# Output norm moved into the last feed-forward, output built in DRAM by accumulating stores, and the stage after the dense attention rearranged

**Profiler page.** How to read it: one execution, slowest core, us unless ns; L and a number is a source line. 1 busy time by engine, 2 the same in 40 slices (tenths; PEclk the granted TensorE clock), 3 DMA queues, 4 the chain that set the end, 5 groups by cost and what they waited for, 6 DMA issues and landing times. The chain is left out here.

```text
span 2715.4 us, 29865 instructions; the slowest of 8 cores (2698.8 to 2715.4 us)
## 1 busy us (share of the span) xinstructions
PE 2186.6 (81%) x9921; PEld 861.0 (32%) x10120; DVE 1003.7 (37%) x1367; ACT 1122.0 (41%) x1260; POOL 164.3 (6%) x167
## 2 busy tenths in 40 slices
PE   4899999999856337887899899987886999999820
PEld 1322222222222113332344344433332444444300
DVE  2223332323214656654423222146555223221155
ACT  3577879888922214554222022025564121111120
POOL 2000000000002430000000000000000000000000
PEclk9999999999978759998999999998998999999965
DMA  8000000000051150000244644320000443444315
GB/s 116 8 9 9 1 9 9 9 1 1 1 155 62 45 110 1 1 1 16 48 77 70 105 70 78 68 68 1 1 1 16 78 74 65 74 72 75 54 48 199
DMA packets 46785, 129.43 MB, mean 48 GB/s; under 512 B 11168, under 2 KB 15520, under 8 KB 44720
## 3 DMA queue, kind: packets, MB, share of 16 engines
q0 software_dynamic: 28656, 89.47, 20.1%
q1 hardware_dynamic: 17984, 38.04, 4.0%
HBM read 200.11 MB, written 16.78 MB: 80 GB/s over the span
## 5 line engine op out<-in xcount | busy, mean ns | idle before, releaser
L753 ACT ACTIVATE PTbuf<-psD,negb 128x1024 bf16<-128x1024 f32 x512 | 547.9, 1117 | 95.8 <-PE psD L636 94.9
L1567 PE MATMUL psF<-xhat,w1b 128*128 128x512 bf16 x1378 | 333.6, 382 | 30.2 <-DMA w1b<-w1t 13.8
L1587 PE MATMUL psF<-Gbuf,w2b 128*128 128x512 bf16 x1379 | 312.2, 387 | 18.4 <-DMA w2b<-w2t 16.9
L1571 PE MATMUL psF<-xhat,w1b 128*128 128x512 bf16 x1320 | 315.3, 379 | 1.3
L1695 DVE SCALAR_TENSOR_TENSOR Gbuf<-psF,s_b1i,gel 128x512 bf16<-128x512 f32 (+1 forms) x176 | 132.1, 751 | 478.0 <-ACT gel L1634 462.2
L1634 ACT ACTIVATE gel<-psF,s_b1i 128x512 bf16<-128x512 f32 x168 | 115.4, 687 | 466.5 <-PE psF L1571 466.5
L652 PE MATMUL psD<-PTbuf,vTM 128*128 128x512 bf16 x982 | 293.6, 388 | 5.0 <-issue 3.8
L636 PE MATMUL psD<-x_res 64*128 64x512 bf16 x1024 | 201.8, 388 | 25.5 <-ACT PTbuf L753 16.8
L1567 PEld LDWEIGHTS psF<-xhat,w1b 128*128 128x128 bf16 x1408 | 137.4, 98 | 201.1 <-issue 43.0
L1587 PEld LDWEIGHTS psF<-Gbuf,w2b 128*128 128x128 bf16 x1408 | 139.5, 99 | 190.8 <-issue 30.9
L1571 PEld LDWEIGHTS psF<-xhat,w1b 128*128 128x128 bf16 x1344 | 131.4, 98 | 158.8 <-issue 0.3
(11 more groups left out here) (234 smaller groups left out, 2212.4 us busy)
## 6 DMA issues: line engine op xcount, KB each, us to landing
w1b<-w1t POOLq DMA_DIRECT2D x84, 512.0 KB, 5.1
w2b<-w2t POOLq DMA_DIRECT2D x32, 704.0 KB, 6.8
x_res<-xq SPq DMA_DIRECT2D x4, 2048.0 KB, 27.0
xsave<-x_res SPq DMA_DIRECT2D x4, 2048.0 KB, 7.5
xo<-xsave SPq DMA_DIRECT2D x4, 2048.0 KB, 12.1
yT<-tmpo SPq DMA_DIRECT2D x4, 2048.0 KB, 7.7
wkvA<-wkvh POOLq DMA_DIRECT2D x6, 1024.0 KB, 21.6
x_res<-xq POOLq DMA_DIRECT2D x4, 1024.0 KB, 30.2
```

Source lines behind the costliest of these rows:

```text
L753: sc.activation(pt[:, sl:sl + 2, :], pb[:, 2 * (gi % 2):2 * (gi % 2) + 2, :], AF.Exp, bias=negb[:, gi // 16:gi // 16 + 1], scale=0.125).th ...
L1567: mm = pe.matmul(pb[:, sg, :], w1b[:, jp, ci, 0:128], xh[:, ci, o:o + QB], start=(ci == 0), stop=(ci == 7))
L1571: mm = pe.matmul(pb[:, 2 + sg, :], w1b[:, jp, ci, 128:256], xh[:, ci, o:o + QB], start=(ci == 0), stop=(ci == 7))
L1587: mm = pe.matmul(pb[:, bank, :], w2b[:, fp, j, :], G[:, j, o:o + QB], start=(j == 0), stop=(j == NJ - 1))
```

**Starting point.**

| what | value |
|---|---|
| time, median of 3 runs | 2731.86 us |
| profiled execution: time / span of its slowest core | 2716.91 us / 2715.4 us |
| PE / ACT / DVE / POOL busy | 2186.6 (81%) / 1122.0 (41%) / 1003.7 (37%) / 164.3 us (6%) |
| feed-forward matmul 128x512 (L1567, L1587), mean busy | 382, 387 ns |
| `x_res<-xq`, 2048 KB, issue to landing | 27.0 us |
| `yT<-tmpo`, 2048 KB, issue to landing | 7.7 us |
| `wkvA<-wkvh`, 1024 KB, issue to landing | 21.6 us |

**Task.**

```python
# one sequence, x: [2048, 1024] float32; ln() subtracts the mean, divides by sqrt(var + 1e-5)
a = dense_attention(ln(x))            # 16 heads of 64, all keys
x = x + ln(a @ proj_w.T + proj_b)     # "A" norm
z = ln(x)                             # "H" norm
for l in range(2):
    z = z + local_attention(shift(z) @ wqkv[l]) @ wo[l]      # 8 heads, window 512
    h = ln(shift(z)) * lg + lb
    u, g = split(h @ w1[l] + b1[l])   # 2 x 2730 wide
    z = z + (u * gelu(g)) @ w2[l] + b2[l]
out = x + ln(z)                       # "O" norm; x is the residual from before the layers
```

**Change tried.**

- The projection's weights are loaded in float32 during the last head pair of dense attention, and VectorE subtracts from each row its mean there, so that the projection's output has mean zero and the A norm needs no sum and no subtraction; the mean of the input x that the first norm left is used for the H norm in the same way. Its statistics need only sums of squares.
- `dense_post_phase` works by single output tiles, without GpSimd's arithmetic. The x blocks are loaded one after the other; the weights of the first local attention are loaded in this stage (before: in the next one).
- The residual less its mean is stored straight to the output `yT` in place of `xsave`; the mean goes to `mx`.
- `out_phase` is gone. In the second half of the last feed-forward, blocks 0 and 1 get their statistics and normalisation between the w1 tiles, and blocks 2 and 3 their sums between the w2 tiles; what is left of them follows. Each normalised tile of 128 x 512 (256 KB) is added to `yT` in DRAM by an accumulating DMA on GpSimd's queue, 32 in all (`yadd`).
- In the first feed-forward the three loads of the next local attention's weights move from the start of the second half to its w1 tiles 6, 10 and 14. All large tiles are cut from one SBUF arena.

```diff
-    b.xsave = ap(nc.dram_tensor("xsave", [4, 128, DC, QB], F32, kind="Internal"))
+    b.mx = ap(nc.dram_tensor("mx", [128, NT], BF16, kind="Internal"))
...
+            if blk == 28:
+                sp.wait_ge(S("qk_mm").h, S("qk_mm").at((7, 7)))
+                sp.dma_start(out=b.wPf, in_=b.projP[:, :, :]).then_inc(S("ld_wp").h, S("ld_wp").tick("wp", 16))
...
+    def centre_vector(ve, c):
+        if c == 0:
+            ve.wait_ge(S("ld_wp").h, S("ld_wp").at("wp"))
+            ve.wait_ge(S("av_mm").h, S("av_mm").at(12 * 16 - 1))
+        ve.reduce_sum(b.wsum[:, c:c + 1], b.wPf[:, c, :], axis=AX.X).then_inc(S("wp_c").h, S("wp_c").tick((c, 0)))
+        ve.wait_ge(S("wp_c").h, S("wp_c").at((c, 0)))
+        ve.tensor_scalar(b.wsum[:, c:c + 1], b.wsum[:, c:c + 1], -1.0 / 1024, None, ALU.mult).then_inc(
+            S("wp_c").h, S("wp_c").tick((c, 1)))
+        ve.wait_ge(S("wp_c").h, S("wp_c").at((c, 1)))
+        ve.tensor_scalar(wP[:, c, :], b.wPf[:, c, :], b.wsum[:, c:c + 1], None, ALU.add).then_inc(
+            S("wp_c").h, S("wp_c").tick((c, 2)))
...
@@ dense_post_phase @@
     def gpsimd(gp):
-        gp.dma_start(out=wP[:], in_=b.projP[:, :, :]).then_inc(S("ld_wp").h, S("ld_wp").tick("wp", 16))
-        for i in range(5):
-            if i < 4:
-                gp.wait_ge(S("att_nrm").h, S("att_nrm").at(i))
-                gp.wait_ge(S("ld_x%d" % i).h, S("ld_x%d" % i).at(i))
-                gp.tensor_tensor(xr(i, VC, 8), xr(i, VC, 8), attb[:, i % 2, VC:8, :], ALU.add).then_inc(
-                    S("x_attp").h, S("x_attp").tick(("p", i)))
-            if i >= 1:
-                q = i - 1
-                gp.wait_ge(S("rstd").h, S("rstd").at(("H", q)))
-                gp.wait_ge(S("st_xs%d" % q).h, S("st_xs%d" % q).at(q))
-                gp.tensor_tensor(xr(q, VC, 8), xr(q, VC, 8), bc(b.stm[:, q * QB:(q + 1) * QB], 8 - VC),
-                                 ALU.subtract).then_inc(S("xp_sub").h, S("xp_sub").tick(q))
-                gp.wait_ge(S("xp_sub").h, S("xp_sub").at(q))
-                gp.tensor_tensor(xr(q, VC, 8), xr(q, VC, 8), bc(b.str_[:, q * QB:(q + 1) * QB], 8 - VC),
-                                 ALU.mult).then_inc(S("x_newp").h, S("x_newp").tick(("p", q)))
+        gp.wait_ge(S("ld_x2").h, S("ld_x2").at(2))
+        extra(gp, 0)
+        extra(gp, 1)
+        extra(gp, 2)
     def sync(sp):
-        for qb in range(NQB):
-            w = S("ld_x%d" % qb)
-            sp.dma_start(out=xr(qb, 0, 8), in_=b.xq[qb]).then_inc(w.h, w.tick(qb, 16))
-        for qb in range(NQB):
-            sp.wait_ge(S("x_att").h, S("x_att").at(("v", qb)))
-            sp.wait_ge(S("x_attp").h, S("x_attp").at(("p", qb)))
-            sp.dma_start(out=b.xsave[qb], in_=xr(qb, 0, 8)).then_inc(S("st_xs%d" % qb).h, S("st_xs%d" % qb).tick(qb, 16))
+        for q in range(NQB):
+            w = S("ld_x%d" % q)
+            if q:
+                sp.wait_ge(S("ld_x%d" % (q - 1)).h, S("ld_x%d" % (q - 1)).at(q - 1))
+            sp.dma_start(out=xr(q, 0, 8), in_=b.xq[q]).then_inc(w.h, w.tick(q, 16))
+        sp.dma_start(out=b.mx, in_=b.stm[:]).then_inc(S("st_mx").h, S("st_mx").tick("mx", 16))
+        for q in range(NQB):
+            s0, s1 = S("st_xs%d" % q), S("st_xt%d" % q)
+            sp.wait_ge(S("x_att").h, S("x_att").at((q, 0)))
+            sp.dma_start(out=rearr(b.yT)[:, 0:4, q * QB:(q + 1) * QB], in_=xr(q, 0, 4)).then_inc(s0.h, s0.tick(q, 16))
+            sp.wait_ge(S("x_att").h, S("x_att").at((q, 1)))
+            sp.dma_start(out=rearr(b.yT)[:, 4:8, q * QB:(q + 1) * QB], in_=xr(q, 4, 8)).then_inc(s1.h, s1.tick(q, 16))
+        sp.wait_ge(S("st_mx").h, S("st_mx").at("mx"))
...
+    def att_tensor(pe, q):
+        if q >= 2:
+            pe.wait_ge(S("lnvar").h, S("lnvar").at(("A", q - 2)))
+        for c in range(8):
+            pe.wait_ge(S("sq_a").h, S("sq_a").at(8 * q + c))
+            mm = pe.matmul(pb[:, 4 + q % 2, :], b.c_on[:], psqA[:, c, :], start=(c == 0), stop=(c == 7))
+        mm.then_inc(S("sumsq").h, S("sumsq").tick(("A", q)))
+    def h2_tensor(pe, q):
+        if q >= 2:
+            pe.wait_ge(S("lnvar").h, S("lnvar").at(("H", q - 2)))
+        elif q == 0:
             pe.wait_ge(S("bpe").h, S("bpe").at("all"))
+        for c in range(8):
+            pe.wait_ge(S("sq").h, S("sq").at(("H", q, c // 4)))
+            mm = pe.matmul(pb[:, 6 + q % 2, :], b.c_on[:], psqH[:, c, :], start=(c == 0), stop=(c == 7))
+        mm.then_inc(S("sumsq").h, S("sumsq").tick(("H", q)))
...
+    def sub_vector(ve, q):
+        ve.wait_ge(S("ld_x%d" % q).h, S("ld_x%d" % q).at(q))
+        ve.tensor_tensor(xr(q, 0, 8), xr(q, 0, 8), mean_x(q, 8), ALU.subtract).then_inc(
+            S("x_sub").h, S("x_sub").tick(q))
+    def att_vector(ve, q, h):
+        at = attb[:, q % 2, 4 * h:4 * h + 4, :]
+        ve.wait_ge(S("rstd").h, S("rstd").at(("A", q)))
+        ve.tensor_tensor(at, at, bc(b.st2r[:], 4), ALU.mult).then_inc(S("att_nrm").h, S("att_nrm").tick((q, h)))
+        ve.wait_ge(S("att_nrm").h, S("att_nrm").at((q, h)))
+        ve.wait_ge(S("x_sub").h, S("x_sub").at(q))
+        ve.tensor_tensor(xr(q, 4 * h, 4 * h + 4), xr(q, 4 * h, 4 * h + 4), at, ALU.add).then_inc(
+            S("x_att").h, S("x_att").tick((q, h)))
+    def scale_vector(ve, q):
+        ve.wait_ge(S("rstd").h, S("rstd").at(("H", q)))
+        ve.wait_ge(S("st_xs%d" % q).h, S("st_xs%d" % q).at(q))
+        ve.tensor_tensor(xr(q, 0, 4), xr(q, 0, 4), rstd_x(q, 4), ALU.mult).then_inc(S("x_new").h, S("x_new").tick((q, 0)))
+        ve.wait_ge(S("st_xt%d" % q).h, S("st_xt%d" % q).at(q))
+        ve.tensor_tensor(xr(q, 4, 8), xr(q, 4, 8), rstd_x(q, 4), ALU.mult).then_inc(
+            S("x_new").h, S("x_new").tick((q, 1)))
...
+        for q in range(NQB):
+            for f in range(8):
+                n = q * 8 + f
+                ve.wait_ge(S("att_ev").h, S("att_ev").at(n))
+                if f == 0 and q:
+                    ve.wait_ge(S("sumsq").h, S("sumsq").at(("A", q - 1)))
+                ve.tensor_tensor(psqA[:, f, :], attb[:, q % 2, f, :], attb[:, q % 2, f, :], ALU.mult).then_inc(
+                    S("sq_a").h, S("sq_a").tick(n))
+                if f == 0:
+                    sub_vector(ve, q)
+                if f in (2, 3) and q:
+                    att_vector(ve, q - 1, f - 2)
+                if f == 5 and q >= 2:
+                    scale_vector(ve, q - 2)
+        att_vector(ve, 3, 0)
+        att_vector(ve, 3, 1)
+        scale_vector(ve, 2)
+        scale_vector(ve, 3)
...
@@ dense_post_phase, tensor @@
+        for q in range(NQB):
+            for f in range(8):
+                proj_tensor(pe, q, f)
+                if f == 0 and q:
+                    att_tensor(pe, q - 1)
+                if f == 2 and q >= 2:
+                    h2_tensor(pe, q - 2)
+        att_tensor(pe, 3)
...
@@ inner_ffn_phase @@
-            if hf and extra is not None:
-                extra(gp)
             for j in range(NJ):
                 jp = j % 2
+                if hf and extra is not None and j in (6, 10, 14):
+                    extra(gp, (j - 6) // 4)
...
+                if hf and last is not None and 13 <= j < 21:
+                    yadd(gp, 0, j - 13)
...
+                if hf and last is not None:
+                    yadd(gp, 1, f)
+        if last is not None:
+            for q in range(2, NQB):
+                for c in range(8):
+                    yadd(gp, q, c)
+            gp.wait_ge(S("st_y").h, S("st_y").at("all"))
+            gp.nop()
+    def yadd(gp, q, c):
+        gp.wait_ge(S("x_new").h, S("x_new").at((q, c // 2)))
+        gp.dma_start(out=rearr(b.yT)[:, c:c + 1, q * QB:(q + 1) * QB], in_=xq(q, c, c + 1),
+                     accum_op=ALU.add).then_inc(S("st_y").h, S("st_y").tick("all", 16))
...
+    def osums_tensor(pe, q, c):
+        k = ("O", q)
+        bank = osum_bank(q)
+        if c == 0 and q == 1:
+            pe.wait_ge(S("var").h, S("var").at(("O", 0)))
+        if q >= 2:
+            pe.wait_ge(S("cast").h, S("cast").at(("O", q, c)))
+            pe.wait_ge(S("sq").h, S("sq").at(("O", q, c)))
+        elif c % 2 == 0:
+            pe.wait_ge(S("cast").h, S("cast").at(("O", q, c // 2)))
+            pe.wait_ge(S("sq").h, S("sq").at(("O", q, c // 2)))
+        sqv = sq4[q - 2][:, c % 4, :] if q >= 2 else psq(c)
+        pe.matmul(pb[:, bank, :], b.c_on[:], ocast(q, c, c + 1)[:, 0, :], start=(c == 0), stop=(c == 7)).then_inc(
+            S("sumx").h, S("sumx").tick(k))
+        pe.matmul(pb[:, bank + 1, :], b.c_on[:], sqv, start=(c == 0), stop=(c == 7)).then_inc(
+            S("sumsq").h, S("sumsq").tick(k))
+        S("sumsq").after[("O", q, c)] = S("sumsq").n
...
+                if hf and last is not None and j in (4, 13):
+                    for c in range(8):
+                        osums_tensor(pe, j // 9, c)
             for f in range(8):
                 for sg in range(2):
                     w2_tensor(pe, hf, f, sg)
```

(161 more changed lines are left out.)

320 lines of the change are left out of this document (88 added, 232 removed).

**Predicted.** Two stretches, after dense attention and at the end, were taken to bound the kernel where the change acts, TensorE setting the pace in neither; 2732 - 125 - 77 - 8 = 2522 us, predicted as 2520 us, between 2465 and 2585 us.

**Outcome.** Run time went down by 8.0%.

The changed kernel takes 2507.05 us (median of 4) against 2723.84 us before (median of 4): a ratio of 0.9197, 95% interval 0.9144 to 0.9251, so 217 us less. One of the four executions of the changed kernel, and some of most kernels here, the kernel before too, were disturbed and slower, and they are left out of the ratios and of all that follows; the other three took 2503.2, 2505.87 and 2508.23 us.

A forecast was written before the change was run, and what follows sets the result against it.

The forecast's parts named there:

- The sum: Whole kernel: start value less the gains of middle, end and first feed-forward, 2732 - 125 - 77 - 8 = 2522 us.
- The middle: Between dense attention and first local attention: some 235 us become 110 us with VectorE setting the pace, a gain of 125.
- the 80 + 30 us: Between dense and local attention: VectorE's four blocks take 80 us, last block's chain and the attention's start about 30 more.
- The change hides both weight loads.: After dense attention: TensorE's waits for the projection's weights, 22.8 us, and the next attention's weights, 39.2 us, go.
- The end: out_phase, 147 us, becomes last statistics, sixteen quarter-block passes and accumulating stores, 48 us; net gain about 77 us.
- If accumulating ones take twice that, the last two blocks need 31 us, partly under the passes.: At the end: accumulating stores taking twice the plain 7.75 us per 2 MB need 31 us for the last two blocks.
- The last feed-forward's cost: Last feed-forward: 64 more matmuls at 0.2 to 0.38 us and two changes of ScalarE's table, together 22 us.
- 8 us from spread loads in the first feed-forward: First feed-forward: spreading the loads there may give 8 us more.
- The way to the other side: Last feed-forward: 32 accumulating stores at 15 us need 480 us, TensorE starves, about 2800 us; chance of slower 0.03.

**Why the prediction was right.**

The time forecast, 2520 us with a range of 2465 to 2585, held the measured 2507 us (2724 before, ratio 0.9197, interval 0.9144 to 0.9251). The main cause is that two serial stretches in which TensorE had been idle for most of the time became shorter. From the last exponential of dense attention to the first V projection of local attention the kernel went from 256.3 to 136.5 us. From the last w2 matmul to the end it went from 148.8 to 49.6 us, of which the last feed-forward gave back 16.4. That the two gains are independent was shown: with the old end put back alone the kernel took 2587 and 2590 us, with the old middle put back alone 2621 us (one execution), and each undone part returned its own stretch (147.4 us and 218.0 us) and left the others.

The sum was better than its total says. It forecast a gain of 125 + 77 + 8 = 210 us, and the spans of the two profiled executions differ by 209.0. The 15 us between the sum's 2522 and the measured 2507 us come from the start value: the sum began at 2732 us, where most executions of the kernel before take 2715 to 2723 us. That the gain came out within 1 us is in part luck, as the points below have errors in both directions.

Point by point:

- **The middle, forecast as 235 to 110 us, a gain of 125.** Measured 256.3 to 136.5, a gain of 119.8. Both lengths were put too low, by 21.3 and 26.5 us, and the errors cancelled, which is luck. The forecast for VectorE's passes, 20 us a block, was good: they measured 76 us for the four. What the 80 + 30 us left out is the 17.9 us between the last exponential and the first projection matmul, and 14.5 us in which VectorE waited for stores (next point but one).
- **What made the middle shorter.** The projection's weights, loaded during dense attention, gave 19.6 us (37.5 to 17.9 from the last exponential to the first projection matmul) where the wait had been 22.8. The rearranged stage gave 95 us: with the local attention's weights loaded at their old place it was still 123.4 against 218.8 us. GpSimd's share of the old arithmetic explains about 13 of these: the old kernel with that work on VectorE had a stretch of 206.2 us. The rest goes with the dropped sums, subtractions and casts (VectorE's main passes in the stage add up to 106 us in that run and to 76 us in the changed kernel) and with the order by tiles; how it divides between them was not tried.
- **"The change hides both weight loads."** This held for TensorE's waits, but what it was worth was not seen. The wait of 39.2 us for the local attention's weights did vanish, but undoing only this part cost 8 us, not 36 to 39. The 3 MB ran beside the residual's stores, these landed up to 33.8 us after issue, and VectorE, which scales the same blocks in place, waited 14.5 us for them, so that the stage grew by 16 us. Issued 25 us later, behind the first two blocks' stores, the same loads cost neither wait, and the kernel took 2492 to 2498 us. The Trainium skill, in DMA: Bandwidth & Descriptors (Queues, rings and completion order), says that each DMA engine takes whole packets from its queues in turn; by that rule two streams share the engines, and the later stores agree with it.
- **The end, forecast as 147 to 48 us.** Measured 148.8 to 49.6. The last statistics took 9 us (forecast 10), the passes 21.4 us (forecast 18), and 19 us followed them (the forecast had 20 left).
- **"If accumulating ones take twice that, the last two blocks need 31 us, partly under the passes."** This held: from the first accumulating store of these blocks to the last landing some 31 us passed, in which the DMA engines were busy nearly all the time. A single tile landed 10.6 us after issue where a plain store of it took 2.9 us. It cost little, as VectorE's 21 us of passes ran meanwhile: with plain stores in their place the kernel took 2498.9 us, 7 us less.
- **The last feed-forward's cost, forecast as 22 us.** Measured 16.4 (478.8 to 495.2) against the kernel before, and 20.1 against the changed kernel with the old end (475.1). Sixty of the 64 added matmuls lie in it; in this stage matmuls that follow each other start 0.216 us apart, so they take some 60 x 0.216 = 13 us (an estimate). The changes of ScalarE's table, counted in the forecast, are not seen in TensorE's waits: none is for ScalarE in this half, and those for VectorE add up to 0.7 us.
- **8 us from spread loads in the first feed-forward.** Measured 9.0 (492.0 to 483.0), and in every kernel that has this part 482.2 to 485.1 us. It was not undone by itself, but the kernels with the loads in one place have a single wait of 11.7 to 12.4 us for w1 there, and those with spread loads none over 1.6 us.
- **The way to the other side,** accumulating stores of 15 us each starving w1 and w2, did not come about. One of the first 16 stores did land 16.6 us after issue, but they overlap: 16 in a row took about 2 us each. In the last feed-forward's second half TensorE waited 8.2 us for w2 and never for w1, against 3.3 and 1.4 us before, and in the other kernels with accumulating stores 3.9 to 4.4 us for w2.

**What to carry to other kernels.**

When TensorE is idle in a tail of a kernel, move the tail's statistics into the matmul stage ahead of it: here the four blocks' statistics took 62 us by themselves, and moved they made the stage ahead 16 to 20 us longer and left 9 us behind it. A hidden load isn't a free one: look at what else is in flight while it runs, above all stores that a pass in place has to wait for, and issue it behind them. Accumulating stores were cheap here because compute that was needed anyway ran at the same time (21 us of passes under 31 us of stores). With the passes made faster, the stores would set the length of this end; that is an estimate from these two numbers and was not tried. Take the start value of a forecast from several executions: 16 us of this one were in it.

**What the runs showed of the hardware.**

- A 256 KB accumulating store to DRAM landed in 10.6 us (7.4 to 13.1) with 16 in a row, in three other kernels in 8.4 to 8.8 us, a plain one on the same queue in 2.9 us (2.5 to 3.6). Its issue held GpSimd 0.87 us against 0.54 us. The 16 kept the DMA engines busy for about 31 us, some 2 us each.
- With 3 MB of loads on GpSimd's queue beside stores on the sync engine's, single store issues took 8.4 and 12.5 us in place of 0.38 us (5.6 and 10.6 us in the kernel with plain stores at the end), and the stores landed up to 33.8 us after issue (13.7 us without these loads).
- A VectorE pass of 2560 float32 elements that started 0.03 us before GpSimd's took 2.83 us. One that started while GpSimd's pass was running took 5.56 us and ended 2.7 us after it. One of 4096 elements without GpSimd took 4.43 us. Four blocks agree.
